# A program written out in full, with the last pair's ending moved into the feed-forward groups and half of each pair's row sums split one visit earlier

## The diff under test

The loops over pairs and over groups are written out. Within each pair but the last, the split of its first 512 sums (index 0) moves from the middle of the next pair to the pair's own end, on ScalarE after step 15 and on VectorE after the joined maxima. At the end, the projection of pair 30 is issued after the turning of group 0. The ending of pair 31 goes the way of the other pairs, through DRAM, and lies in groups 1 to 4: its sums are split in group 1, spread and inverted in group 2, its output is normalised in group 3, projected and added in group 4. The norms of groups 0 and 1 begin earlier in pair 31. The feed-forward buffers `sil` and `h_buf` leave `probs` for other tiles, and `x1_buf` has three buffers in place of two. The diff, cut to its core:

```diff
...
         w_stage = [stage[:, k * HD:(k + 1) * HD] for k in range(3)]
         ffn_int = [stage[:, 3 * HD + k * HIDDEN:3 * HD + (k + 1) * HIDDEN].bitcast(I32) for k in range(3)]
         ffn_f = [stage[:, 3 * HD + (3 + k) * HIDDEN:3 * HD + (4 + k) * HIDDEN] for k in range(3)]
-        sil = stage[:, 0:HB * GROUP]
-        h_buf = [stage[:, (1 + s) * HB * GROUP:(2 + s) * HB * GROUP] for s in range(2)]
-        x1_buf = [a[0][:, :].bitcast(F32) for a in (q_hi, q_lo)]
-        x1_t = [a[0][:, :].bitcast(F32) for a in (k_hi, k_lo)]
+        sil_a = v_slot[0][:, :, :].rearrange("p t n -> p (t n)")
+        sil_b = x_slot[:, :, :].rearrange("p l n -> p (l n)").bitcast(F32)
+        sil = [sil_a[:, 0:GROUP], sil_a[:, GROUP:2 * GROUP], sil_b[:, 0:GROUP]]
+        h_all = w_split[:, :, :, :].rearrange("p j k n -> p (j k n)").bitcast(F32)
+        h_buf = [h_all[:, s * HB * GROUP:(s + 1) * HB * GROUP] for s in range(2)]
+        x1_buf = [a[0][:, :].bitcast(F32) for a in (q_hi, q_lo, k_lo)]
+        x1_t = [a[0][:, :].bitcast(F32) for a in (k_hi, m_tile)]
         spare = x_split[:, :, :, :].rearrange("p b l n -> p (b l n)").bitcast(F32)
         t_buf, r1_buf, r2_buf, out_buf = ([spare[:, (2 * k + s) * GROUP:(2 * k + s + 1) * GROUP] for s in range(2)]
...
         def over_pairs(eng, pair, last_pair):
-            for k in range(3):
-                pair(Pair(eng, k // 2, k % 2), k, False)
-            with eng.Fori(1, (PAIRS - 2) // 2) as i:
-                kept = {}
-                for off in (1, 2):
-                    this = Pair(eng, i, off)
-                    this.kept = kept
-                    pair(this, 2, False)
-            last_pair(Pair(eng, LAST // 2, LAST % 2))
+            for number in range(LAST):
+                pair(Pair(eng, 0, number), min(number, 2), False)
+            last_pair(Pair(eng, 0, LAST))
         def over_groups(eng, step):
-            def alone(number):
-                step(Pair(eng, 0, number), lambda k: 0 <= number + k < GROUPS)
-            alone(0)
-            alone(1)
-            with eng.Fori(1, GROUPS // 2 - 1) as i:
-                kept = {}
-                for off in range(2):
-                    g = Pair(eng, i, off)
-                    g.kept = kept
-                    step(g, lambda k: True)
-            for number in range(GROUPS - 2, GROUPS + 1):
-                alone(number)
+            for number in range(GROUPS + 1):
+                def has(k, number=number):
+                    return 0 <= number + k < GROUPS
+                step(Pair(eng, 0, number), has)
         def split_tiles(a):
             return a.rearrange("p (t d) -> p t d", d=D)
...
                 if n <= LAST:
                     place_max(n)
             fetch_wp(LAST)
+            fetch_sums(LAST)
+            spread_inverse(LAST)
             with sp.Fori(0, GROUPS // 2) as i:
                 for s in range(2):
...
                 g0, g1 = Pair(pool, 0, 0), Pair(pool, 0, 1)
                 heads = slice(0, 1) if last else slice(0, 2)
+                if last:
+                    rstd_of(g0, 0, True)
                 for c in range(2):
                     tot = prob_sum[p.parity][:, c, heads, :]
                     for kt in range(1, KT):
...
                             pool.wait_ge(summed, p.times(2 * ADDS, done - 1))
                             a = tot
                         pool.tensor_tensor(tot, a, probs[:, kt, heads, :], ALU.add).then_inc(summed, 1)
+                        if last and done == 1:
+                            rstd_of(g1, 0, True)
                         if last and done == 7:
-                            rstd_of(g0, 0, True)
+                            add_x(g0)
                         if last and done == 8:
-                            add_x(g0)
-                        if last and done == 11:
+                            add_x(g1)
+                        if last and done == 10:
                             rstd_of(g0, 1, False)
-                            rstd_of(g1, 0, True)
                 if last:
-                    add_x(g1)
+                    rstd_of(g1, 1, False)
             def rstd_of(g, k, shifted):
...
                 for step in range(STEPS):
                     exp(p, step, first, last)
                     if step == 7 and behind:
-                        split_sum(q, 0)
                         split_sum(q, 1)
+                    if step == STEPS - 1 and not last:
+                        split_sum(p, 0)
+                    if step == 8 and last:
+                        first_norm(Pair(act, 0, 0))
+                        first_norm(Pair(act, 0, 1))
                     if step == 8:
                         keep_o(p, 0, behind < 2)
                     if step == SPREAD_AT and behind:
                         keep_sum(q, ring_of("SPREAD"), behind == 1)
-                    if step == 11 and last:
-                        first_norm(Pair(act, 0, 0))
                 if not last:
                     keep_max_rows(n)
+                if last:
+                    turn_kept(Pair(act, 0, 0))
                 keep_o(p, 1, False)
             def apply(g, k, dst, src, done):
...
                 act.wait_ge(gated, g.times(HB, j + 1))
                 if not g.begin:
                     act.wait_ge(h_ready, g.times(HB, j + 1 - HB))
-                act.activation(sil[:, j * GROUP:(j + 1) * GROUP], gate_ps[j], ACT.Silu).then_inc(silu_done, 1)
+                act.activation(sil[j], gate_ps[j], ACT.Silu).then_inc(silu_done, 1)
             def group(g, has):
                 if has(0):
                     silu(g, 0)
+                if g.number == 1:
+                    split_sum(end, 0, True)
+                    split_sum(end, 1, True)
+                if g.number == 2:
+                    keep_sum(end, late, False)
                 if has(2):
                     first_norm(g.step(2))
                 if has(0):
...
             over_pairs(act, pair, lambda p: pair(p, 2, True))
             end = Pair(act, LAST // 2, LAST % 2)
-            turn_kept(Pair(act, 0, 0))
-            first_norm(Pair(act, 0, 1))
-            split_sum(end, 0, True)
-            split_sum(end, 1, True)
-            keep_sum(end, side, False)
             over_groups(act, group)
...
                     if step == SPREAD_AT and behind:
                         ring_free(p, "SPREAD", absent)
                         spread_sum(q, ring_of("SPREAD"))
-                if last:
-                    project_o(q, side)
-            over_pairs(pe, pair, lambda p: pair(p, 2, True))
             end = Pair(pe, LAST // 2, LAST % 2)
-            def project_end(half):
-                for t in range(KT // 2):
...
             def group(g, has):
                 if has(0):
                     gate_up(g, 0)
-                if g.number == 0:
-                    pe.wait_ge(y_added, LAST)
-                    spread_sum(end, side)
-                    pe.wait_ge(o_kept, 2 * PAIRS)
-                if g.number == 1:
-                    pe.wait_ge(end_added, 1)
-                    project_end(1)
-                    pe.wait_ge(end_added, 2)
+                if g.number == 2:
+                    pe.wait_ge(h_ready, g.times(HB))
+                    spread_sum(end, late)
+                if g.number == 4:
+                    pe.wait_ge(h_ready, g.times(HB))
+                    project_o(end, late)
                 if has(-1):
                     down(g.step(-1))
                 if has(0):
...
                 if has(1):
                     turn(g.step(1))
                 if g.number == 0:
+                    pe.wait_ge(o_kept, 2 * PAIRS)
+                    pe.wait_ge(y_added, LAST)
+                if g.number == 2:
                     pe.wait_ge(sum_kept, PAIRS)
+                if g.number == 4:
+                    pe.wait_ge(y_added, PAIRS)
                 if has(0):
                     gate_up(g, 2)
-                if g.number == 0:
-                    pe.wait_ge(wp_here[end.parity], end.second(16, 16))
-                    project_end(0)
+            over_pairs(pe, pair, lambda p: pair(p, 2, True))
             turn(Pair(pe, 0, 0))
+            project_o(end.step(-1), side)
             over_groups(pe, group)
...
                 for m in range(MAXJ):
                     max_tiles(n, m)
                     if m == 8 and behind:
-                        split_sum(q, 0)
                         split_sum(q, 1)
                     if m == 12 and behind:
                         invert(q, behind == 1)
                 join_max(n)
+                split_sum(p, 0)
                 if behind:
                     norm_o(q, behind == 1)
...
                 q, r = p.step(-1), p.step(-2)
                 g0, g1 = Pair(dve, 0, 0), Pair(dve, 0, 1)
                 add_y(r, ring_of("O"))
+                dve.wait_ge(y_added, PAIRS - PB)
+                first_norm(g0)
+                first_norm(g1)
                 for c in range(2):
```

(88 more changed lines are left out.)

## What the kernel has to compute

```python
# attention: x is (4, 1024, 128), w_q, w_k and w_v are (128, 1024), w_proj is (1024, 128)
attn = jnp.einsum('bnqd,bnkd->bnqk', q, k) * 64 ** -0.5
attn = jax.nn.softmax(attn, axis=-1)
o = jnp.einsum('bnqk,bnkd->bnqd', attn, v)
y = o.transpose(0, 2, 1, 3).reshape(4, 1024, 1024) @ w_proj + b_proj + x
y = (y - mean(y)) * rsqrt(var(y) + 1e-6) * ln_gamma + ln_beta
x = _layernorm(x + y)
# feed-forward: w_gate and w_up are int (384, 128), w_down is int (128, 384), all scaled by 1/127
h = jax.nn.silu(x @ w_gate.T) * (x @ w_up.T)
x = _layernorm(x + h @ w_down.T)
```

## Baseline

| | before |
|---|---|
| time, median of 3 runs | 1427.33 us (1424.41 to 1428.32) |
| profiled execution, its own time | 1425.68 us |
| profiled execution, its span | 1423.9 us |
| granted TensorE clock, mean | 0.983 of full speed |
| TensorE busy | 1347.4 us (95%) |
| VectorE busy | 1088.2 us (76%) |
| ScalarE busy | 813.4 us (57%) |
| GpSimd busy | 1197.6 us (84%) |
| instruction transfers (queues 8 and 14) | 30 packets, 0.37 MB |

### Profiler output for the unedited kernel

One profiled execution on the slowest core, in us unless ns is written; L12 is line 12 of the kernel. 1 busy time (PEld: TensorE's weight loads), 2 busy tenths in 40 slices (PEclk: granted clock), 3 DMA queues, 4 the chain that ended last, 5 costly groups with the idle time before them and its releaser, 6 DMA issues.

```text
span 1423.9 us, 26705 instructions
## 1 busy us (share of the span) xinstructions
PE 1347.4 (95%) x9481; PEld 575.9 (40%) x9481; DVE 1088.2 (76%) x1063; ACT 813.4 (57%) x911; POOL 1197.6 (84%) x566
## 2 busy tenths in 40 slices
PE   4899999999999999999999999999999999997796
PEld 2334444334444444434444444433444444432454
DVE  5677777788878777778877877778887877777774
ACT  3366555666556655566655655565665565555354
POOL 5389989988888888988888888998888888898463
PEclk9899999999999999999999999999999999999799
DMA  4000000010000000010000000100000000000001
GB/s 145 7 9 24 24 24 24 23 35 17 8 22 23 23 23 23 23 37 15 9 21 22 23 23 23 37 23 23 15 8 22 23 23 23 17 17 18 0 23 38
DMA packets 43214, 34.13 MB, mean 24 GB/s; under 512 B 20784, under 2 KB 38320, under 8 KB 43184
## 3 DMA queue, kind: packets, MB, share of 16 engines
q1 hardware_dynamic: 41376, 31.39, 8.0%
q10 hardware_dynamic: 1808, 2.36, 0.5%
HBM read 22.81 MB, written 2.35 MB: 18 GB/s over the span
## 4 chain that ended last, share of the span: by engine, by line
PE 66%; DVE 16%; issue 10%; ACT 5%; POOL 2%; DMA 1%; DVEq 0%; ACTq 0%; POOLq 0%; SPq 0%
PE ps L810 23%; PE ps L830 17%; PE ps L815 7%; DVE sum_split L1044 7%; PE ps L790 7%; PE ps L743 5%; DVE y_tok L1058 3%; PE ps L841 2%; PE ps L849 2%; ACT sum_split L614 2%; DVE k_lo L1017 1%; ACT k_hi L569 1%; DVE tile_max L1022 1%; DVE q_lo L1011 1%; PE ps L955 1%
## 5 line engine op out<-in xcount | busy, mean ns | idle before, releaser
L486 POOL TENSOR_TENSOR prob_sum<-prob_sum,probs 128x1024 f32<-128x1024 f32 (+1 forms) x384 | 973.0, 2534 | 33.3 <-POOL prob_sum L486 0.5
L1022 DVE TENSOR_REDUCE tile_max<-ps 128x2 f32<-128x1024 f32 x512 | 591.0, 1215 | 64.8 <-PE ps L790 61.2
L598 ACT ACTIVATE probs<-ps 128x1024 f32<-128x1024 f32 x512 | 522.7, 1023 | 62.4 <-PE ps L815 29.8
L830 PE MATMUL ps<-probs,v_slot 128*64 128x512 f32 x2048 | 455.2, 595 | 0.0
L830 PEld LDWEIGHTS ps<-probs,v_slot 128*64 128x64 f32 x2048 | 153.9, 137 | 263.0 <-issue 224.7
L486 POOL TENSOR_TENSOR prob_sum<-probs 128x1024 f32<-128x1024 f32 (+1 forms) x64 | 149.5, 2335 | 116.6 <-ACT probs L598 116.5
L1044 DVE TENSOR_TENSOR sum_split<-prob_sum,sum_split 128x1024 f16<-128x1024 f32 x64 | 196.4, 3107 | 18.4 <-ACT sum_split L614 18.2
L790 PE MATMUL ps<-k_hi,q_hi 64*128 64x512 f16 x1024 | 197.5, 383 | 11.6 <-DVE tile_max L1022 11.4
L810 PE MATMUL ps<-q_hi,k_hi 64*128 64x512 f16 x1024 | 196.6, 381 | 5.6 <-ACT probs L598 2.3
L810 PE MATMUL ps<-q_hi,k_lo 64*128 64x512 f16 x1024 | 194.2, 376 | 0.0
L810 PE MATMUL ps<-q_lo,k_hi 64*128 64x512 f16 x1024 | 194.2, 376 | 0.0
(11 more groups left out here) (92 smaller groups left out, 952.2 us busy)
## 6 DMA issues: line engine op xcount, KB each, us to landing
row_inv<-inv_dram SPq DMA_DIRECT2D x62, 256.0 KB, 3.8
w_slot<-w_split SPq DMA_DIRECT2D x31, 192.0 KB, 2.2
x_tok<-in_L_attn_x_dram SPq DMA_DIRECT2D x4, 512.0 KB, 13.6
x_slot<-x_split SPq DMA_DIRECT2D x4, 512.0 KB, 2.9
wp_slot<-in_L_attn_w_proj_dram SPq DMA_DIRECT2D x32, 64.0 KB, 2.1
out_dram<-x_split SPq DMA_DIRECT2D x8, 256.0 KB, 2.3
m_tile<-max_rows SPq DMA_DIRECT2D x64, 2.0 KB
sum_t<-row_sum SPq DMA_DIRECT2D x62, 4.0 KB, 2.0
```

The source lines that it names most:

```text
L486: pool.tensor_tensor(tot, a, probs[:, kt, heads, :], ALU.add).then_inc(summed, 1)
L598: act.activation(probs[:, step % KT, :, :], ring_of(f"S{step}").rearrange("p (h n) -> p h n", h=2), ACT.Exp).then_inc(exped, 1)
L830: mm = pe.matmul(o_ps[ROWS[h], :], v_slot[p.parity][:, kt, ROWS[h]], probs[:, kt, h, :], start=kt == 0, stop=kt == KT - 1)
L1022: dve.tensor_reduce(tile_max[:, m // 2::KT, m % 2], couple_of(m).rearrange("p (h n) -> p h n", h=2), AX_X, ALU.max).then_inc(row_max, 1)
```

## Measured

Change in run time: -2.7%.

The changed kernel takes 1387.70 us (median of 4 runs, 1387.27 to 1388.03) against 1425.97 us before, a ratio of 0.9728 (95% interval 0.9712 to 0.9743): 38.3 us less. The prediction was 1402 us, 1388 to 1419.

The account below looks back on a forecast made before the run. The prediction took TensorE to set the pace inside a pair, almost never idle. Its terms, -15 (split), -5 (way into group 0), -11 and +6 (groups), summed to -25 us, giving 1402 us, range 1388 to 1419.

Parts of the forecast that it names:

- TensorE's one regular wait: Inside a pair, TensorE waits for VectorE's second subtraction of the previous pair's sums: 15.3 us in 29 pairs, expected to vanish.
- the moved split: In the pairs, taking one of two subtractions out of the middle of the next pair should save about 15 us.
- the moved half: At the pair's own end, its work falls into idle time of VectorE and ScalarE; priced at nothing on both.
- The rival of a slower, written-out program: Instruction supply costs 28 formerly looped pairs 1.5 us each: +42 us, about 1444 us; slower by over 0.3% had chance 0.09.
- The way into group 0: At the end, normalising pair 30 earlier and turning group 0 ahead of its projection should give 5 us.
- The groups: At the end, groups 0 and 1 take about 11 us each, -11 us; work moved into later groups returns +6 us.

## Afterwards

### Why the prediction had the right sign and the wrong size

**The main cause.** The prediction said that TensorE's one regular wait in a pair of heads was for VectorE's second split of the row sums. It gave the gain in the pairs, 15 us, to the moved split, and counted the written-out program as a risk only, with no gain. That is the step that failed. The pairs gave 34.2 us, and they gave it because ScalarE's loop was gone. With the loop over pairs written out on ScalarE alone the kernel took 1391.7 us, as with all engines written out (1391.6 to 1395.6 us); written out on all engines but ScalarE, it took 1432.6 us, against 1426.5 us for the kernel before beside it. In the changed kernel, both halves put back into their old place cost nothing: 1387.6 against 1387.7 us. So the sign was right by luck as far as the pairs go: the edit that was to give the gain gave none, and the one that was feared gave it. That the moved half would itself cost nothing was right: the pairs take 38.48 or 38.49 us with either place.

**How the loop cost it.** In the loop, ScalarE's exponential stood behind a register instruction that itself waited for the finished scores; in the records of the kernel before one such instruction starts at 848.38 us, as the scores are done, and the exponential 0.08 us later. The scores go through two buffers, so TensorE's scores of a step wait for the exponential of two steps earlier. Two steps in the looped pair, in the timeline of the kernel before: L790 makes a tile for the maxima, L810 begins the scores.

```profile
847.10 0.38 PE L790 MATMUL ps<-k_hi,q_hi 64*128 64x512 f16 x2
...
847.32 0.38 PE L810 MATMUL ps<-q_hi,k_hi 64*128 64x512 f16 x2
...
847.38 6.58 ACT L598 ACTIVATE probs<-ps 128x1024 f32<-128x1024 f32 x6 [0.21 <-PE ps L815]
...
848.18 0.38 PE L790 MATMUL ps<-k_hi,q_hi 64*128 64x512 f16 x2
...
848.46 0.39 PE L810 MATMUL ps<-q_hi,k_hi 64*128 64x512 f16 x2
```

And in the changed kernel:

```profile
827.17 8.58 ACT L581 ACTIVATE probs<-ps 128x1024 f32<-128x1024 f32 x8 [0.40 <-PE ps L802]
...
828.04 0.38 PE L777 MATMUL ps<-k_hi,q_hi 64*128 64x512 f16 x2
...
828.26 0.38 PE L797 MATMUL ps<-q_hi,k_hi 64*128 64x512 f16 x2
...
829.12 0.38 PE L777 MATMUL ps<-k_hi,q_hi 64*128 64x512 f16 x2
...
829.34 0.38 PE L797 MATMUL ps<-q_hi,k_hi 64*128 64x512 f16 x2
```

Before, the scores follow the maxima after 0.22 us in one step and after 0.28 us in the next (the pair shown is an even one); in the changed kernel it is 0.22 us in both. Gaps so small do not show as idle time, since the records of neighbouring matmuls overlap: that is why TensorE looked almost fully busy. They add up to 0.31 us over the first steps of an even pair. In the odd pairs two register instructions stand between the scores and the exponential in five of these steps, the longer gap is 0.35 or 0.36 us, and the sum is 0.61 us. Putting the wait for the scores last on ScalarE, with all loops and all register instructions kept, brought most pairs to 38.48 us and the kernel to 1402.1 us (ratio 0.9832). In the pairs that were written out before, the same order laid the wait for the scores on a semaphore instruction of 0.04 us ahead of the exponential, and there the gap of 0.28 us appeared: pair 2 went from 38.49 to 39.96 us, 0.72 us of it a wait for the split. So the place of the wait is shown as the cause, and neither the number of register instructions nor the loop as such. What this run lacks to the written-out ones is largely TensorE's wait for the split, 5.7 us in 7 pairs.

**Why the split's wait went with it.** The prediction took the wait for the split as a matter of VectorE's work, 15.3 us in 29 pairs. It was 12.8 us in 28 pairs, the other 2.5 us being a wait for pair 31's sums in group 0, and it was one of timing against GpSimd. The splits and the spreading matmuls in a looped pair of the kernel before:

```profile
854.94 6.46 DVE L1044 TENSOR_TENSOR sum_split<-prob_sum,sum_split 128x1024 f16<-128x1024 f32 x2 [0.51 <-ACT sum_split L614]
...
861.54 1.05 PE L841 MATMUL ps<-sum_split,ones 128*64 128x512 f16 x8 [0.55 <-DVE sum_split L1044]
```

In pair 2 of the same kernel, written out:

```profile
140.37 4.53 DVE L1044 TENSOR_TENSOR sum_split<-prob_sum,sum_split 128x1024 f16<-128x1024 f32 x2 [0.20 <-ACT sum_split L614]
...
146.25 1.03 PE L841 MATMUL ps<-sum_split,ones 128*64 128x512 f16 x8
```

The two splits took 6.46 us where each began while GpSimd was adding, and 4.53 us where the first began just ahead of an addition; then they are done before the weighing is. It is so throughout: in the kernel before, the 58 splits up to pair 29's that began during an addition took 3.04 to 3.39 us, and the two that did not took 1.23 us. In the run with the reordered waits, TensorE waited in just the 7 pairs in which the first split began 0.006 to 0.13 us after an addition had begun; in the others it began sooner and took 1.23 us. The Trainium skill, in "SBUF — State Buffer", section "Who interferes with whom", says that a VectorE instruction with two SBUF inputs and a GpSimd instruction that reads SBUF block each other, and that the order of issue decides which waits; by that rule, the trace agrees: 1.23 us for a split that came first, 3.04 to 3.39 us for one that came second. With the loops kept and only the first split moved, the wait did go (1406.0 us, ratio 0.9873, 18 us less), so the forecast of 15 us was near for a kernel that keeps its loops. The mistake was to credit it beside an edit that removed the same wait.

**The trace before had it.** Pair 2, written out, took 38.49 us and pair 3, looped, 39.81 us, and the prediction read one looped pair only. The 10% of "issue" on the chain of waits (1% after) was a weaker sign: with the three other engines written out it fell to 3%, and the time did not fall.

**The rival of a slower, written-out program**, forecast at up to 42 us, did not come: in the changed kernel pairs 2 to 29 take 38.48 or 38.49 us, while the instruction transfers grew from 0.37 to 1.50 MB. The Trainium skill, in "Runtime: NRT & Kernel Launch", section "Instruction fetch mechanics", says that the sequencer streams a long program and hides most of the cost; by that rule, the trace agrees. The Trainium skill says in the same section that a taken branch to instructions not yet fetched stalls the engine; writing out the three other engines gained nothing here (ratio 1.0042), so no such stall limited the pairs on them.

**The way into group 0** was forecast to give 5 us, by normalising pair 30 earlier and turning group 0 ahead of its projection, and gave 0.4. This step failed too. From the end of pair 31's second visit (the weighing of steps 8 to 15) to the first matmul of group 0 it was 10.2 us (1311.69 to 1321.92) and is 9.8 (1279.67 to 1289.47). Normalising earlier in VectorE's order did not make it earlier in time: it began 2.6 us after the second visit's end before, and 3.9 us after it now. VectorE in pair 31 of the changed kernel: statistics of group 0, the reciprocals, the normalisation.

```profile
1269.73 0.87 DVE L1104 BATCH_NORM_STATS2 parts<-x_split 128x6 f32<-128x128 f32 x4 [7.98 <-POOL x_split L506]
...
1275.99 0.24 DVE L1014 RECIPROCAL inv_t<-sum_t 128x16 f32<-128x16 f32 x1
...
1283.56 2.28 DVE L1028 TENSOR_TENSOR o_norm<-o_raw,row_inv 128x1024 f32<-128x1024 f32 x1
```

VectorE stood 7.98 us for GpSimd's part of group 0's norm, and its own additions piled up behind that. The reciprocals came 3.4 us after the second visit had begun (1272.58); before, they came 4.2 us ahead of it. That this wait is the cause is argued from the order of the rows; no run took it away. With both halves of the split back in their old place this wait was 9.38 us, and the way into group 0 was 11.6 us, which fits.

**The groups** were forecast at -11 and +6 us, -5 in all; from the start of group 0 to the end it was 102.0 us and is 96.0, so -6. Group 0 takes 11.3 us as forecast, and group 1 8.9, so the two gave 13.5 us, and what moved into the later groups took 7.5 us. These terms came out near the forecast; they are read from the traces, as no run changed the ending alone. Pair 31's steps gave 1.4 us that were not forecast, 23.8 against 22.4 us from its first visit (the weighing of steps 0 to 7) to the end of its second. With the start, which took 3.6 us longer, together: -34.2 -1.4 -0.4 -6.0 +3.6 = -38.4 us between the two spans.

### What to carry to other kernels

Where a loop compares semaphores with registers, look in the records at which instruction carries the wait for the data that comes last. It should be the one that uses the data. Reorder the waits until it is, or write out the one engine on the tight cycle. The order that did it in the loops here undid it in the written-out pairs, so look again after each edit. Where a trace holds the same stage both looped and written out, compare the two before anything else. When two edits attack the same wait, their worth does not add, and each has to be priced with the other in place.

### What the runs showed of the hardware

Register instructions of 0.035 us that carry a wait cost this kernel 1.26 us in a pair of 39.75, the wait for the split that they bring about included: the 24 us of the reordered waits came without one register instruction less. A semaphore instruction of 0.038 us in the same place opened the same gap of 0.28 us. A split of 1.23 us on VectorE took up to 3.45 us beside GpSimd's additions, and an addition of 2.36 us took up to 3.45 us beside a split. A thousandth of a microsecond decided which: with the waits reordered, or ScalarE alone written out, first splits that began up to 0.005 us after an addition still took 1.23 us, and those that began 0.006 to 0.13 us after one took 3.32 to 3.45 us. The start of the program, up to pair 0's first visit, took between 64.0 and 67.6 us in the eight traces; why it varies was not tried.
